# Drive of nine steps in 32 made by ScalarE on transposed rows and TensorE transposes, in place of a VectorE multiply

## What was changed

There are now 10 pooled steps, 13 plain ones and 9 in `ACTED`; they take turns, pooled, acted, plain. For an acted step ScalarE multiplies rows of du that lie transposed (tokens on partitions) by a column of B as its per-partition scale, eight instructions of 128x192 each, placed two and three steps ahead; TensorE transposes the product back with twelve 128x128 transposes, tile C into `b_bank`, tiles A and B into `drive[:, 2]` and `second`. VectorE only scans in such a step. The transposed du and B are made once for each chunk by seven `turn` parts (four transposes on TensorE and one ScalarE copy each). The decays have a ring of three steps that both directions share, so their zero edges are written again six times a chunk and in each pooled step. `KEEP` and `ROOM` of the fill go from 17 and 20 to 15 and 19, and `squares` shares its memory with `yc`. The core of the diff:

```diff
-RING = 2
+RING = 3
-POOLED = (3, 4, 5, 7, 8, 10, 11, 12, 14, 15, 17, 18, 20, 21, 23, 24, 26, 27, 29, 30)
+POOLED = (3, 6, 9, 12, 15, 18, 21, 24, 27, 30)
+ACTED = (4, 7, 10, 13, 16, 19, 22, 25, 28)
+SCALE_AT = {s - 3 + a: (s, range(a * BLOCKS, (a + 1) * BLOCKS)) for s in ACTED for a in range(2)}
...
 # "tensor"; "scalar" has the same, and ("turn", 5) at 20
+        ("turn", 2): (5,), ("turn", 3): (8,), ("turn", 4): (13,), ("turn", 5): (19,), ("turn", ROWS): (22,),
+        ("turn", 0): (27,), ("turn", 1): (29,),
...
-OWN, KEEP, ROOM = 10.5, 17, 20
+OWN, KEEP, ROOM = 10.5, 15, 19
...
 # tensor
+            def turn_drive(c, s):
+
+                def turn_tile(dst, t):
+                    for b in range(BLOCKS):
+                        i = pe.transpose(dst[:, b * 128:(b + 1) * 128],
+                                         drive_rows[:, b, t, :, :].rearrange("p h n -> p (h n)"), ident[:, :])
+                    return i
+
+                pe.wait_ge(scaled, SCALE_PARTS * (acted_no(c, s) + 1))
+                bank_free(c, s)
+                turn_tile(b_bank, 2).then_inc(turned_c, 1)
+                pe.wait_ge(scanned_ab, at(c, NS, s - 1))
+                pe.wait_ge(scanned, at(c, NS, s - 1))
+                turn_tile(drive[:, 2, :], 0)
+                pe.wait_ge(scanned, at(c, NS, s))
+                turn_tile(second, 1).then_inc(turned_ab, 1)
...
 # scalar
+            def scale_rows(c, s, parts):
...
+                    act.activation(drive_rows[:, b, :, half, :], du_rows[:, k % 2, b, :].rearrange("p (t n) -> p t n", t=TILES),
+                                   ACT.Identity, scale=b_rows[:, c % 2, b, k, half * NPAIRS + n:half * NPAIRS + n + 1]).then_inc(scaled, 1)
...
 # vector
+                if acted:
+                    dve.wait_ge(turned_c, acted_no(c, s) + 1)
+                    scan_of(hs[:, slot, 2, :], decay[:, ring, 2, :], b_bank[:, :], scanned)
+                    dve.wait_ge(turned_ab, acted_no(c, s) + 1)
+                    scan_of(flat(hs[:, slot, 0:2, :]), flat(decay[:, ring, 0:2, :]), flat(drive[:, 2:4, :]), scanned_ab)
+                    return
```

More of the change, by code:

```diff
@@ L50 @@
 SKIP_A, SKIP_B = 6, 24
-POOLED = (3, 4, 5, 7, 8, 10, 11, 12, 14, 15, 17, 18, 20, 21, 23, 24, 26, 27, 29, 30)
-TURNED = min(s for s in POOLED if s >= NS // 2)
+POOLED = (3, 6, 9, 12, 15, 18, 21, 24, 27, 30)
+ACTED = (4, 7, 10, 13, 16, 19, 22, 25, 28)
+DRIVEN = [s for s in range(NS) if s not in ACTED]
+BLOCKS = T // 128
+SCALE_PARTS = 2 * BLOCKS
+SCALE_AT = {s - 3 + a: (s, range(a * BLOCKS, (a + 1) * BLOCKS)) for s in ACTED for a in range(2)}
 AHEAD = 3
@@ L80 @@
 JOIN = 3
+ROWS = 6
 STEPS_OF = {
@@ L94 @@
         ("prep", CONV_B): (13,), ("post", 0): (14, 16), ("dt", 5): (15,), ("prep", RANK): (17,), ("post", 1): (19, 20),
-        ("prep", PROJ): (20,), ("dt", 0): (21,), ("dt", 1): (23,),
+        ("turn", 5): (20,), ("prep", PROJ): (20,), ("dt", 0): (21,), ("dt", 1): (23,),
         ("prep", GATE_A): (24,), ("prep", GATE_B): (25,), ("prep", MEAN): (27,), ("prep", VAR): (29,), ("post", 2): (31,),
+        ("turn", 2): (5,), ("turn", 3): (8,), ("turn", 4): (13,), ("turn", ROWS): (22,), ("turn", 0): (27,), ("turn", 1): (29,),
     },
@@ L113 @@
 START = [("prep", 0, n) for n in (MEAN, VAR, CONV_A, CONV_B, RANK, PROJ)] + [("dt", 0, 0), ("dt", 0, 1)] + [
+    ("turn", 0, ROWS), ("turn", 0, 0), ("turn", 0, 1),
     ("prep", 0, GATE_A), ("prep", 0, GATE_B), ("prep", 1, MEAN), ("prep", 1, VAR)]
@@ L119, in pooled_no, with plain_no, acted_no, second_user @@
     return len(POOLED) * c + POOLED.index(s)
+def plain_no(c, s):
+    return (len(DRIVEN) - len(POOLED)) * c + sum(r not in POOLED for r in DRIVEN if r < s)
 def driven_no(c, s):
-    return (NS - len(POOLED)) * c + sum(r not in POOLED for r in range(s))
+    return len(DRIVEN) * c + sum(r < s for r in DRIVEN)
+def acted_no(c, s):
+    return len(ACTED) * c + ACTED.index(s)
+def second_user(s):
+    return max(r - wrap for wrap in (0, NS) for r in POOLED + ACTED if r - wrap < s)
 def chunk_of(c, what, n):
@@ L132, in chunk_of @@
         return c + 1 if n < 2 else c
+    if what == "turn":
+        return c + 1 if n < 2 or n == ROWS else c
     return c + 2 if n in (MEAN, VAR) else c + 1
-OWN, KEEP, ROOM = 10.5, 17, 20
-PASSES = {("prep", RANK): 8, ("prep", PROJ): 8, ("post", 0): 8, ("post", 1): 8, ("post", 2): 16}
+OWN, KEEP, ROOM = 10.5, 15, 19
+PASSES = {("turn", n): 2 for n in range(ROWS + 1)} | {("prep", RANK): 8, ("prep", PROJ): 8, ("post", 0): 8, ("post", 1): 8, ("post", 2): 16}
 def passes(what, n, part):
@@ L197, in space_block @@
         dts = sb("dts", [128, T])
-        squares = sb("squares", [C, T])
         stage = sb("stage", [128, STAGES, 2, T])
@@ L207, in space_block @@
         cent = hprep
-        sq = lnv = squares
+        sq = lnv = yc[0:C]
         norm_gb = sb("norm_gb", [C, 2])
@@ L221, in space_block @@
         margin = yln[:, 0:FIELD // 128]
-        decay = sb("decay", [128, 2, RING, TILES, T])
+        decay = sb("decay", [128, RING, TILES, T])
         hs = sb("hs", [128, STATES, TILES, T])
@@ L228, in space_block @@
         zeros = sb("zeros", [128, 2], BF16)
+        du_rows = sb("du_rows", [128, 2, BLOCKS, DN])
+        b_rows = sb("b_rows", [128, 2, BLOCKS, K, N])
+        drive_rows = sb("drive_rows", [128, BLOCKS, TILES, 2, DB])
         acted = hs[0:C].rearrange("c s n t -> c (s n) t")[:, 0:CHUNKS, :]
         b_bank = ps("b_bank", [128, T])
-        second = ps("second", [128, T])
+        drive = ps("drive", [128, TILES + 1, T])
+        second = drive[:, TILES, :]
         decay_c = second
-        drive = ps("drive", [128, TILES, T])
         y_a = ps("y_a", [128, T])
@@ L250, in space_block @@
         zeros_set, edged = sem("zeros_set"), sem("edged")
+        rows_full, rows_out = sem("rows_full"), sem("rows_out")
+        scaled, turned_c, turned_ab = sem("scaled"), sem("turned_c"), sem("turned_ab")
         driven_pool, b_loaded = sem("driven_pool"), [sem(f"b_loaded{i}") for i in range(2)]
@@ L274, in space_block @@
         COPIES = 4 * 16
+        TURN_OF = {n: i for i, n in enumerate((ROWS, 0, 1, 2, 3, 4, 5))}
         NFIRST, NCONST = 6, 12
@@ L297, in step_done, with run @@
             e.wait_ge(scanned, count)
-        def run(name, main, work_part, start=START):
+        def run(name, main, work_part, start=START, behind=None):
             beside = PARTS[name]
@@ L310, in run @@
                             work_part(what, chunk_of(c, what, n), n, part)
+                    if behind:
+                        behind(c, s)
             main(chunks, None)
@@ L467, in fill, with bank_free @@
                               skip_group_check=True)
+            def bank_free(c, s):
+                if s == 0 and c == 0:
+                    return
+                if s and s - 1 in ACTED:
+                    pe.wait_ge(scanned, at(c, NS, s))
+                else:
+                    pe.wait_ge(driven, driven_no(c, s))
             def choose_b(c, s):
+                if s in ACTED:
+                    turn_drive(c, s)
+                    return
                 k, n = STEPS[s]
-                if s or c:
-                    pe.wait_ge(driven, at(c, NS, s))
+                bank_free(c, s)
                 if s == 0:
@@ L565, in dt, with turn @@
                 pe.matmul(work[:, :], w_dt[ranks, v, :], dts[ranks, :], start=True, stop=True).then_inc(dt_full, 1)
+            def turn(c, n):
+                take_bank(rows_out, at(c, NV + 1, TURN_OF[n] + 1))
+                if n < NV:
+                    pe.wait_ge(dt_pool, at(c, NV, n + 1))
+                else:
+                    pe.wait_ge(prep_act, at(c, PA, ACT_PROJ))
+                for b in range(BLOCKS):
+                    src = stage[:, n % STAGES, 1, b * 128:(b + 1) * 128] if n < NV else proj[:, c % 2, b * 128:(b + 1) * 128]
+                    i = pe.transpose(work[:, b * 128:(b + 1) * 128], src, ident[:, :])
+                i.then_inc(rows_full, 1)
             def post(c, n, part):
@@ L606, in work_part @@
                     dt(c, n)
+                elif what == "turn":
+                    turn(c, n)
                 else:
@@ L643, in main, with behind, turn @@
                     decays(c + 1, 0)
+            def behind(c, s):
+                if s in SCALE_AT:
+                    scale_rows(c, *SCALE_AT[s])
+            def scale_rows(c, s, parts):
+                k, n = STEPS[s]
+                for part in parts:
+                    half, b = part // BLOCKS, part % BLOCKS
+                    if part == 0:
+                        act.wait_ge(rows_out, at(c, NV + 1, 1 + max(TURN_OF[ROWS], *(TURN_OF[v] for v, (j, kind) in enumerate(DELTAS)
+                                                                                 if j == (k // 2 * 2 if kind else k)))))
+                        act.wait_ge(turned_ab, acted_no(c, s))
+                    act.activation(drive_rows[:, b, :, half, :], du_rows[:, k % 2, b, :].rearrange("p (t n) -> p t n", t=TILES),
```

(68 more changed lines are left out.)

## The program it belongs to

```python
def step(h, inp):
    u_l, d_l, B_l, C_l = inp
    dA = jnp.exp(d_l[..., None] * A)                         # the decay
    h = h * dA + (d_l * u_l)[..., None] * B_l[:, :, None, :] # du times B: the drive
    y = jnp.einsum('bkdn,bkn->bkd', h, C_l)
    return (h, y)
```

## Where the time went without the edit

| | of the profiled execution |
|---|---|
| its time, its span | 1525.8 us, 1523.1 us |
| spans of the eight cores | 1515.7 to 1523.1 us |
| granted clock of the cores | 0.923 to 0.929 |
| PE busy | 1327.3 us (87%) |
| DVE busy | 1309.2 us (86%) |
| POOL busy | 1222.5 us (80%) |
| ACT busy | 938.5 us (62%) |
| L899 POOL, states by C, x256 | 881.9 us busy, 3449 ns each |
| L823 DVE, all scans | 686.8 + 194.2 us busy |
| L662 ACT, all decays | 395.3 + 107.6 us busy |
| L914 POOL, drive of tile C, x160 | 204.4 us busy, 1277 ns each |

### Its profile

The page is one execution under the profiler, slowest core; times in us unless marked ns, Lnnn a source line. Parts: engine busy times, 40 slices in busy tenths (PEclk is TensorE's granted clock), DMA queues, the critical chain, the costliest instruction groups (busy, mean ns, idle before and its releaser), DMA issues. The chain is left out here.

```text
span 1523.1 us, 14132 instructions; the slowest of 8 cores (1515.7 to 1523.1 us)
## 1 busy us (share of the span) xinstructions
PE 1327.3 (87%) x4079; PEld 383.7 (25%) x4079; DVE 1309.2 (86%) x1063; ACT 938.5 (62%) x1329; POOL 1222.5 (80%) x540
## 2 busy tenths in 40 slices
PE   3689899989999999998999899899998888955886
PEld 1122222222222222222222222222222222212432
DVE  2089999999999999999999999999999999813464
ACT  3666675767576756685767566756675654214574
POOL 3079998989898989899999999999988999711252
PEclk9779998999999999899999999999899999956998
DMA  5345455655455535544445445545544454111000
GB/s 155 90 110 145 131 132 118 142 129 142 114 146 138 140 102 142 140 123 120 138 137 142 112 138 147 131 115 133 146 117 132 127 156 110 48 31 29 1 1 21
DMA packets 91719, 174.00 MB, mean 114 GB/s; under 512 B 19637, under 2 KB 21017, under 8 KB 91514
## 3 DMA queue, kind: packets, MB, share of 16 engines
q1 hardware_dynamic: 91642, 173.11, 43.3%
HBM read 118.00 MB, written 4.65 MB: 81 GB/s over the span
## 5 line engine op out<-in xcount | busy, mean ns | idle before, releaser
L899 POOL TENSOR_TENSOR hs<-hs,c_all 128x1536 f32<-128x1536 f32 x256 | 881.9, 3449 | 97.1 <-DVE hs L823 84.0
L823 DVE TENSOR_TENSOR_SCAN hs<-decay,drive 128x1024 f32<-128x1024 f32 (+1 forms) x352 | 686.8, 1973 | 0.0
L662 ACT ACTIVATE decay<-dd,a_neg 128x504 f32<-128x504 f32 x608 | 395.3, 706 | 226.0 <-DVE hs L823 225.0
L816 DVE TENSOR_TENSOR drive<-dd,b_bank 128x1024 f32<-128x1024 f32 (+1 forms) x352 | 369.9, 1076 | 46.0 <-PE b_bank L476 30.2
L476 PE MATMUL b_bank<-proj,sel 32*128 32x512 f32 x512 | 293.5, 653 | 97.0 <-DVE drive L816 96.1
L490 PE MATMUL y_a<-hs,fold 128*64 128x512 f32 x1024 | 303.8, 655 | 3.8 <-POOL hs L899 3.3
L914 POOL TENSOR_TENSOR drive_c<-dd,b_all 128x512 f32<-128x512 f32 x160 | 204.4, 1277 | 0.0
L823 DVE TENSOR_TENSOR_SCAN hs<-second,drive_c 128x512 f32<-128x512 f32 x160 | 194.2, 1214 | 0.0
L466 PE MATMUL y_a<-zeros 128*128 128x512 bf16 x701 | 189.3, 401 | 0.0
L476 PEld LDWEIGHTS b_bank<-proj,sel 32*128 32x128 f32 x512 | 76.1, 186 | 324.4 <-DVE drive L816 263.1
L533 PE MATMUL work<-pad,w_tap 97*128 97x512 f32 x270 | 144.1, 666 | 2.9 <-POOL pad L923 2.9
(11 more groups left out here) (183 smaller groups left out, 953.6 us busy)
## 6 DMA issues: line engine op xcount, KB each, us to landing
c_all<-crow_scratch SPq DMA_DIRECT2D x512, 128.0 KB, 3.2
dd<-stage SPq DMA_DIRECT2D x192, 256.0 KB, 4.6
b_all<-crow_scratch SPq DMA_DIRECT2D x320, 128.0 KB, 3.2
crow_scratch<-proj SPq DMA_DIRECT2D x8, 256.0 KB, 3.5
image<-in_x SPq DMA_DIRECT2D x4, 384.0 KB, 6.8
act_scratch<-hs SPq DMA_DIRECT2D x1, 1536.0 KB, 7.4
hact<-act_scratch SPq DMA_DIRECT2D x8, 192.0 KB, 3.2
hprep<-act_scratch SPq DMA_DIRECT2D x7, 192.0 KB, 4.5
```

Source lines behind the costliest of these rows:

```text
L662: i = act.activation(dst[:, :, lo:hi], src[:, :, lo:hi], ACT.Exp, scale=a_neg[:, k, t, n:n + 1])
L816: dve.tensor_tensor(drive[:, tiles, :], dd[:, place_no(c, k) % PLACES, tiles, 1, :], b_bank[:, :].rearrange("p (o t) -> p o t", o=1).broad ...
L823: dve.tensor_tensor_scan(dst, dec, drv, 0.0, ALU.mult, ALU.add).then_inc(done, 1)
L899: pool.tensor_tensor(r, r, c_all[:, at(c, NS, s) % CRING, :].rearrange("p (o t) -> p o t", o=1).broadcast_to([128, TILES, T]), ALU.mult).t ...
```

## On the chip

Change in run time: +3.8%.

The changed kernel takes 1585.84 us (median of four runs) against 1525.62 us, 1.038 times as long (interval 1.031 to 1.045). It is slower by 60 us; the forecast was 52 us faster. In some executions the cores of one die show a lower granted clock and take longer: in one of the four runs of the changed kernel the median core of one die took 1607.9 us at a clock of 0.891, that of the other 1574.7 us at 0.923.

A forecast was written before the change was run, and what follows sets the result against it. VectorE, busy 157.8 of 160 us in a chunk, was taken as the limit until another engine fills up. From 1526 us, 82 saved on VectorE and 30 of waits added gave 1474 us, range 1446 to 1514.

The forecast's parts named there:

- the term of 30 us in the sum: Eight chunks: VectorE waits 3 to 5 us a chunk for decays or scaled rows, 30 us in all, added to the time.
- ScalarE's work: Per chunk: scalings add 31.7 us, copies 4, edges 3; 107.9 us become about 146 of a chunk of 150.
- the bursts: ScalarE's strict order: table load, activation and load back beside the scalings; a ring of three hides only part of them.
- VectorE's saving: Per chunk: nine drives of tiles A and B lost, one of tile C gained; 10.3 us less, 82 over eight chunks.
- TensorE as "no limit": Chunks: TensorE gains a few microseconds, given back by smaller fill; twelve transposes take 1.5 us, a spread of B 1.15.
- For GpSimd VectorE did not wait: Chunks: GpSimd, at 150.1 of 160 us, is relieved of ten drives a chunk and does not bind.
- The rival that was named: Chunks: scalings and waits put ScalarE over 160 us, VectorE waits in every burst; about 1560 us; chance of slower 0.11.

## Review

### Why the prediction was wrong

**The main cause.** The work that the change puts on ScalarE is more than ScalarE's queue takes in without keeping VectorE and TensorE waiting. The change puts 214 us of scalings, and some copies and edges, into that queue; with the scalings left out and everything else kept the kernel took 1489.3 us in place of 1585.8, and with the scalings kept but 205 us of table loads taken out of the same queue it took 1490.2 us. Two different pieces of about the same size bring back the same 96 us, so the amount of work in the queue counts, not that it is scalings. (Their granted clock in the profiled runs is a little higher, 0.927 to 0.938 against 0.921 to 0.927.)

**The step that failed** is the term of 30 us in the sum, the 3 to 5 us in a chunk that VectorE was to wait for decays or scaled rows. It was read from ScalarE's work alone: 108 us of a chunk would become about 146 of 150, and that was taken to fit but for small waits. ScalarE's work came out even smaller than that: 224 us more in the whole run, 28 a chunk where 39 were forecast, 131 us of a chunk of 163. It did not fit all the same. VectorE's idle time grew by 139 us where 30 were forecast. In 960 us, about six chunks, VectorE waits 57 us for ScalarE (10 a chunk) and 65 us for TensorE (11 a chunk), which itself waits 95 us for ScalarE in that stretch, where the trace before noted no such wait. So the forecast of 1526 - 82 + 30 = 1474 us, with 1446 to 1514 as its range, became, by the measured terms, 1526 - 78 + 139 = 1587 us; 1585.8 us were measured.

**Why 131 us of 163 do not fit.** ScalarE takes its instructions in a fixed order, and between the decays stand results of TensorE that it must wait for: 29 us of a chunk. In the trace of the changed kernel it waits 4.67 us for the last taps of the convolution and then has 6.4 us of other work ahead of the next decays, and VectorE later stands 1.6 us until the decays of an acted step are done. Before, ScalarE had a lead over VectorE from which such a burst could be paid: it stood 206 us of 960 waiting for scans. In the changed kernel that is 15 us. The forecast had the bursts in mind, but gave them no length and did not set them against the lead.

That such waits for TensorE are lost time, and add up with the work, is only partly shown. With the waits of SiLU and softplus for TensorE taken away, and no work, the kernel took 1555.8 us, 30 less, 9 of them ahead of the first step: they cost something, but far less than the 121 us that they came to, and less than a like amount of work (205 us of table loads brought 96). And a wait for TensorE can be plain spare time: in the two kernels with about 210 us less on ScalarE these waits are 242 and 269 us of 960, more than the 171 of the changed kernel, and VectorE waits only 5 and 10 us for ScalarE; with the old steps and only the ring, the edges and the fill of the change they are 204 us, and VectorE waits 1 us. So ScalarE's idle time, split by what ends it, does not say beforehand how much work it can take. Which bursts cost the 57 us, and how much of it, no run separates.

**VectorE's saving was right.** 10.3 us a chunk or 82 us were forecast; its busy time fell by 78 us. Near the end of the last chunk, where ScalarE has nothing else to do, VectorE runs without waits. The saving was more than used up elsewhere by its waits.

**TensorE as "no limit"** was right for its busy time (1327 us before, 1321 after; an acted step's twelve transposes take 1.5 us, as forecast) and wrong for its order. VectorE waits 58 us for the spread of B in 960 us, against 12 before. In an acted step B cannot be spread until the scan of tile C has read the same bank, and 2.3 us of scan are left to hide 1.1 us of matmuls and whatever TensorE has in front of them; how much of the 58 us each of the two costs, no run separates. With the scalings left out 53 us of waits for TensorE remained in the stretch, so this is a cost of its own. It helps to keep the kernel without the scalings at 1489 us; it is not what makes the change slower, since that kernel is 36 us faster than the one before. For GpSimd VectorE did not wait in the 960 us, before or after, as forecast.

**Not forecast:** the start is 6.9 us longer, as the first three turn parts are done one after the other ahead of the first step.

**The rival that was named,** ScalarE over 160 us a chunk with its scalings and waits, and VectorE waiting in every burst, at about 1560 us, is the nearest to what happened: ScalarE's work and its waits for TensorE come to 160 us of a chunk of 163. It had been given a chance of 0.11.

The Trainium skill, in "PSUM — Partial Sum Buffer", section "Engine vs sequencer instructions", says that the queues of ScalarE, VectorE and GpSimd are strict FIFO. The trace agrees: ScalarE stood 4.67 us at a table load that waited for the taps, with the decays of the next step behind it.

What stays open: how much of the 96 us another order of the parts on ScalarE and TensorE would bring back with all work in place. It wasn't tried.

### What to carry to other kernels

Before work is moved to an engine that looks idle, look at its lead over the engine that sets the pace and at the bursts in its order, and not only at its busy share. Here ScalarE was busy 62% of the time. It waited 206 us of 960 for VectorE's scans, which was its lead, 33 us in a chunk of 156; the change added 28 us of work to a chunk that was to become 10 us shorter, 38 together. The lead was gone. This comparison is a warning and not a rule: the time that ScalarE waited for TensorE turned out to be partly lost and partly spare, and only the runs with work taken out of the queue showed that its work was the cause.

A bank that serves two purposes in turn can take away the time in which the next operand could be made: look at the shortest step, not the mean. (The bank alone was not varied here.)

### What the runs showed of the hardware

Between a table load and the activation behind it no further time passes here. In the changed kernel's trace a load of 1.28 us starts at 829.77 us, the softplus at 831.07, the load back at 831.68 and the next activation at 832.98: each follows 1.30 us behind the start of its load. The Trainium skill, in "ScalarE: Activation LUTs", What ACT_TABLE_LOAD costs, gives 1283 ns for the load and about 1380 ns of drain on top; the load agrees (mean 1283 ns), and no such drain shows in this trace.

Scalings of 128x192 with a scale per partition took 443 ns each and 214 us for 576, so back to back 371 ns. Twelve fp32 transposes of 128x128 in a row took 1.5 us (from 827.17 to 828.70 us), 0.13 us each, while the record of one is 289 to 302 ns.

With 395 records of zero matmuls in place of 701 and the rest of TensorE's matmuls alike, the granted clock was 0.873 to 0.894 in place of 0.923 to 0.929. The fill was not changed alone, so its part in this is not shown.
